# Token mixing of the last two units' gates moved from the weights to VectorE

### What does this kernel compute?

```python
x_prev = jnp.concatenate([jnp.zeros((B, 1, C), x.dtype), x[:, :-1, :]], axis=1)
xr = mu_r * x + (1.0 - mu_r) * x_prev
xk = mu_k * x + (1.0 - mu_k) * x_prev
r = jax.nn.sigmoid(jnp.einsum('btc,dc->btd', xr, W_r))
k = jnp.einsum('btc,dc->btd', xk, W_k)
k_act = jnp.square(jax.nn.relu(k))
out = r * jnp.einsum('btc,dc->btd', k_act, W_v)
...
x = x + _layernorm(_L0_attn_ref(_layernorm(x), ...))
x = x + _layernorm(_L0_ffn_ref(_layernorm(x), ...))
```

### What was edited?

For units 14 and 15, t is centred and scaled on VectorE (`scale_t_vector`) instead of scaled on ScalarE. Once the transposed tokens are copied to SBUF, VectorE forms their difference from the previous token (`mix_difference`) and from it the mixed tokens of the gates (`mix_gates`), in ring buffers that are free by then. `gates` of these units then runs one product per tile with the plain weights instead of two. The keys stay as they were (`MIX_KEYS` is empty). The other calls keep their order.

```diff
+T_ON_VECTOR = (14, 15)
+MIX_GATES = (14, 15)
+MIX_KEYS = ()
...
-            square_k(11); copy_tT(12); tanh_r(11); scale_f(8); relu_k(12); copy_tT(13); square_k(12); scale_t(14)
-            tanh_r(12); scale_f(9); relu_k(13); copy_tT(14); square_k(13); scale_t(15); tanh_r(13); scale_f(10)
+            square_k(11); copy_tT(12); tanh_r(11); scale_f(8); relu_k(12); copy_tT(13); square_k(12)
+            tanh_r(12); scale_f(9); relu_k(13); copy_tT(14); square_k(13); tanh_r(13); scale_f(10)
...
+            def scale_t_vector(u):
+                dve.wait_ge(t_scale, u + 1)
+                after(dve, tT_ready, u - D + 1)
+                for j in range(TILES):
+                    last = v_.scalar_tensor_tensor(tile(t_scaled[u % D], j), xa(u, j), t_raw[:, u * TILES + j, 1:2],
+                                                   col(t_r, u, j).to_broadcast([P, P]), ALU.subtract, ALU.mult)
+                last.then_inc(ts_vector_ready, 1)
...
+            def mix_difference(u):
...
+                dve.wait_ge(tT_copied, u + 1)
+                v_.tensor_tensor(by_halves(xn[u % D]), tsT[u % D][:, :, 1:SEQ + 1], tsT[u % D][:, :, 0:SEQ],
+                                 ALU.subtract).then_inc(mix_differences, 1)
+
+            def mix_gates(u):
+
+                dve.wait_ge(mix_differences, mixed_units.index(u) + 1)
+                v_.scalar_tensor_tensor(by_halves(xn_pow[u % D]), by_halves(xn[u % D]), mu_cols[:, 0:1],
+                                        tsT[u % D][:, :, 0:SEQ], ALU.mult, ALU.add).then_inc(gate_mixed, 1)
...
-            t_stats_of(15); gate(12); f_stats_of(12); gate_fused(); stats_fused(); shift_fused(); centre_fused()
+            t_stats_of(15); scale_t_vector(14); gate(12); scale_t_vector(15); f_stats_of(12); mix_difference(14); mix_gates(14); gate_fused(); stats_fused(); shift_fused(); centre_fused(); mix_difference(15); mix_gates(15)
             add_f_late(11); add_fused(); subtract_y_mean(); gate(14)
...
             def gates(u):
...
+                if u in MIX_GATES:
+                    pe.wait_ge(gate_mixed, MIX_GATES.index(u) + 1)
+                    for j in range(TILES):
+                        last = t_.matmul(tile(ps_r, j), tile(xn_pow[u % D], j), w_rk_T[:, 0, :], start=True, stop=True)
+                    last.then_inc(r_ready, 1)
+                    return
```

More of the change, by code:

```diff
@@ L117, in sandwich @@
         f_scaled, out_ready, out_ready_late, stored = (sem(n) for n in ("f_scaled", "out_ready", "out_ready_late", "stored"))
+        ts_vector_ready, mix_differences, gate_mixed, key_mixed = (sem(n) for n in (
+            "ts_vector_ready", "mix_differences", "gate_mixed", "key_mixed"))
         v_half = sem("v_half")
@@ L648, in add_fused, with by_halves, mix_keys @@
                 last.then_inc(out_fused, 1)
+            def scale_t_vector(u):
[5 more added lines that the diff above has]
+                last.then_inc(ts_vector_ready, 1)
+            mixed_units = sorted(set(MIX_GATES) | set(MIX_KEYS))
+            def by_halves(t):
+                return t[:].rearrange("p (q l) -> p q l", l=SEQ)
+            def mix_difference(u):
+                if u == mixed_units[0]:
+                    dve.wait_ge(s_mu, 16 * 2)
+                    dve.wait_ge(xn_pow_ready, UNITS)
+                    dve.wait_ge(prefix_ready, UNITS)
+                    dve.wait_ge(xT_ready, UNITS)
+                dve.wait_ge(tT_copied, u + 1)
[5 more added lines that the diff above has]
+                                        tsT[u % D][:, :, 0:SEQ], ALU.mult, ALU.add).then_inc(gate_mixed, 1)
+            def mix_keys(u):
+                dve.wait_ge(mix_differences, mixed_units.index(u) + 1)
+                v_.scalar_tensor_tensor(by_halves(conv_scaled[u % D]), by_halves(xn[u % D]), mu_cols[:, 1:2],
+                                        tsT[u % D][:, :, 0:SEQ], ALU.mult, ALU.add).then_inc(key_mixed, 1)
             def subtract_y_mean():
                 dve.wait_ge(last_y_mean, 1)
-                dve.wait_ge(ts_ready, UNITS - len(T_ON_POOL))
+                dve.wait_ge(ts_vector_ready, T_ON_VECTOR.index(LAST) + 1)
                 dve.wait_ge(t_stats, UNITS)
@@ L840, in transpose_t @@
                     pe.wait_ge(ts_pool_ready, T_ON_POOL.index(u) + 1)
+                elif u in T_ON_VECTOR:
+                    pe.wait_ge(ts_vector_ready, T_ON_VECTOR.index(u) + 1)
                 else:
-                    pe.wait_ge(ts_ready, u + 1 - sum(v < u for v in T_ON_POOL))
+                    pe.wait_ge(ts_ready, u + 1 - sum(v < u for v in T_ON_POOL + T_ON_VECTOR))
                 after(pe, tT_copied, u)
@@ L854, in keys @@
                 k_out = ps_k[:].rearrange("p (q l) -> p q l", l=SEQ)
+                if u in MIX_KEYS:
+                    pe.wait_ge(key_mixed, MIX_KEYS.index(u) + 1)
+                    t_.matmul(ps_k[:], w_rk_T[:, 1, :], conv_scaled[u % D][:], start=True, stop=True).then_inc(k_ready, 1)
+                    return
                 t_.matmul(k_out, mixed_T[:, 2, :], tsT[u % D][:, :, 1:SEQ + 1], start=True, stop=False)
```

### What does the profiler show before the change?

The page is one execution under the profiler, slowest core; times in us unless marked ns, Lnnn a source line. Parts: engine busy times, 40 slices in busy tenths (PEclk is TensorE's granted clock), DMA queues, the critical chain, the costliest instruction groups (busy, mean ns, idle before and its releaser), DMA issues.

```text
span 148.5 us, 3239 instructions
## 1 busy us (share of the span) xinstructions
PE 135.5 (91%) x950; PEld 116.0 (78%) x950; DVE 130.8 (88%) x372; ACT 129.6 (87%) x388; POOL 127.5 (86%) x176
## 2 busy tenths in 40 slices
PE   6778888989999999999999999999999999999910
PEld 6667787876988799797979797988887887777900
DVE  0989999999999988999997999998999899339981
ACT  4878999799699999979779999959998988999940
POOL 4599999998989988989896998978999899978282
PEclk9999999999999999999999999999999999999995
DMA  3999900000000002000200002200200200424524
GB/s 89 235 328 272 299 22 0 0 2 0 0 4 0 0 0 77 0 2 0 75 0 0 0 4 71 73 0 7 71 2 0 71 4 0 141 68 138 152 72 141
DMA packets 18705, 8.99 MB, mean 61 GB/s; under 512 B 1536, under 2 KB 18688, under 8 KB 18688
## 3 DMA queue, kind: packets, MB, share of 16 engines
q1 hardware_dynamic: 17840, 8.52, 19.7%
q10 hardware_dynamic: 848, 0.26, 0.7%
HBM read 4.59 MB, written 4.19 MB: 59 GB/s over the span
## 4 chain that ended last, share of the span: by engine, by line
PE 73%; POOL 17%; DVE 4%; DMA 2%; issue 1%; POOLq 1%; ACT 0%
PE ps_k L855 9%; PE ps_k L856 9%; PE ps_r L867 9%; PE ps_r L866 9%; PE ps_tv L876 9%; PE ps_z L833 7%; POOL x_r L227 5%; POOL xn_pow L236 5%; PE ps_tv L846 5%; PE ps_prefix L813 4%; PE ps_z L834 4%; PE ps_xT L805 3%; PE ps_prefix L819 2%; PE ps_prefix L815 2%; DMA a_col<-in_A_param 2%
## 5 line engine op out<-in xcount | busy, mean ns | idle before, releaser
L370 ACT ACTIVATE xn<-x_all,x_bias,x_r 128x128 f32<-128x128 f32 x64 | 26.4, 499 | 1.1 <-POOL x_bias L218 0.6
L867 PE MATMUL ps_r<-mixed_T,tsT 128*128 128x128 f32 x128 | 24.7, 275 | 0.0
L866 PE MATMUL ps_r<-mixed_T,tsT 128*128 128x128 f32 x128 | 24.7, 275 | 0.0
L833 PE MATMUL ps_z<-pv_T,gelu 128*128 128x128 f32 x128 | 22.1, 275 | 0.0
L426 ACT ACTIVATE f_normal<-f,out_bias,yf_r 128x128 f32<-128x128 f32 x48 | 19.8, 493 | 1.5 <-POOL out_bias L285 1.5
L236 POOL TENSOR_TENSOR xn_pow<-xn,pow_token 128x512 f32<-128x512 f32 x16 | 20.3, 1273 | 0.0
L866 PEld LDWEIGHTS ps_r<-mixed_T,tsT 128*128 128x128 f32 x128 | 19.5, 192 | 0.5 <-issue 0.5
L833 PEld LDWEIGHTS ps_z<-pv_T,gelu 128*128 128x128 f32 x128 | 19.4, 191 | 0.5 <-issue 0.5
L389 ACT ACTIVATE junk<-ps_z 128x128 f32<-128x128 f32 x64 | 16.7, 280 | 3.2 <-PE ps_z L834 3.2
L867 PEld LDWEIGHTS ps_r<-mixed_T,tsT 128*128 128x128 f32 x128 | 19.4, 192 | 0.0
L834 PE MATMUL ps_z<-ident,xnT 128*128 128x128 f32 x64 | 17.4, 273 | 0.0
(11 more groups left out here) (112 smaller groups left out, 360.1 us busy)
## 6 DMA issues: line engine op xcount, KB each, us to landing
out_x<-x_all SPq DMA_DIRECT2D x15, 256.0 KB, 2.2
x_all<-in_x SPq DMA_DIRECT2D x7, 512.0 KB, 6.0
x_all<-in_x SPq DMA_DIRECT2D x2, 128.0 KB, 2.8
x_all<-in_x SPq DMA_DIRECT2D x1, 256.0 KB, 3.2
out_x<-x_all SPq DMA_DIRECT2D x1, 128.0 KB, 1.8
out_x<-x_all ACTq DMA_DIRECT2D x1, 128.0 KB, 1.9
w_pv<-in_W_proj ACTq DMA_DIRECT2D x1, 64.0 KB, 2.6
w_pv<-in_W_v ACTq DMA_DIRECT2D x1, 64.0 KB, 4.5
```

The lines of the kernel that those rows point to most:

```text
L370: last = a_.activation(tile(xn[u % D], j), xa(u, j), ACT.Identity, bias=col(x_bias, u, j), scale=col(x_r, u, j))
L833: t_.matmul(tile(ps_z[u % 3], j), tile(gelu[u % D], j), pv_T[:, 0, :], start=True, stop=False)
L866: t_.matmul(tile(ps_r, j), tsT[u % D][:, q, l + 1:l + 1 + P], mixed_T[:, 0, :], start=True, stop=False)
L867: last = t_.matmul(tile(ps_r, j), tsT[u % D][:, q, l:l + P], mixed_T[:, 1, :], start=False, stop=True)
```

### What were the times without the change?

| | |
|---|---|
| time, median of 3 runs | 150.51 us (150.22 to 150.79) |
| the profiled execution | 150.25 us, its span 148.5 us |
| TensorE busy | 135.5 us (91%) |
| VectorE busy | 130.8 us (88%) |
| ScalarE busy | 129.6 us (87%) |
| GpSimd busy | 127.5 us (86%) |
| chain that ended last | TensorE 73%, GpSimd 17%, VectorE 4% |

### Faster or slower?

Slower: a run takes 0.93% more time than it did.

The changed kernel takes 151.70 us (median of 6 runs, 151.4 to 152.85) against 150.47 us for the kernel before; the ratio is 1.0093, 95% interval 1.0066 to 1.012. The profiled execution took 151.64 us, its span is 149.9 us, 1.4 us above that of before.

The account below looks back on a forecast made before the run. The prediction took VectorE's gate of unit 14 to set the end: 1.40 us of new calls less 0.27, 0.17 and 0.16 gives 0.80, so 150.51 + 0.80 = 151.3 us, range 150.6 to 152.1.

Parts of the forecast that it names:

- TensorE's saving: TensorE's gates of units 14 and 15: about 0.9 us saved each, not on the chain behind unit 14's gate.
- Two new calls for unit 15: VectorE ahead of unit 14's gate: a difference and a multiply-add on x512, estimated to add 1.40 us.
- the idle time before the late addition of unit 11: VectorE's idle stretch before that addition: filled by the new calls, giving back 0.27 us.
- the wait of the add of unit 13: VectorE after the late addition: part of the add's delay judged a wait, giving back an estimated 0.17 us.
- The mixing of unit 14 and the scalings of t: VectorE before unit 13's gate: these calls fall into 3.35 us of idle time and cost nothing.
- the gate of unit 13 even starts 0.16 us sooner: VectorE: that gate no longer waits for a tanh behind ScalarE's scaling of unit 15, worth about 0.16 us.
- The scalings of t cost nothing: VectorE: both scalings fit into the 3.35 us idle before unit 13's gate, at no cost.
- Behind the gate of unit 14 everything is released by it: After VectorE's gate of unit 14: every step follows it, so the end moves by the same 0.80 us.
- The way to a smaller loss: Mixing calls on VectorE, operands all in SBUF, take about 0.45 us each instead of 0.70; time 150.8 us.

### Why was the prediction right, and where it was not?

The prediction was 151.3 us, 0.8 us slower; the kernel measured 151.70 us, 1.23 us slower than the kernel before beside it. The direction and its main cause were right: the change trades 1.8 us of TensorE's products for calls on VectorE, and at the end VectorE, not TensorE, holds the path. That path runs through VectorE's gate of unit 14, the call that multiplies that unit's values by their gates.

The main cause of the slower time is the mixing of unit 15: its difference and multiply-add take 1.38 us of VectorE ahead of the gate of unit 14. With unit 15 alone mixed that gate came 0.74 us late and the kernel took 151.40 us against 150.36. The second cause is the mixing of unit 14, which ran against GpSimd. With unit 14 alone mixed the gate came 0.37 us late and the kernel took 150.97 us. How late that gate came is counted from VectorE's last statistics of t, since the part ahead of them differs by up to half a microsecond between traces. In the changed kernel it came 1.21 us late and the end 1.25 us. The two parts add up in the gate (1.11 of 1.21 us) but not in the times, 1.04 and 0.61 us longer apart against 1.23 together. With unit 15 alone 0.42 us of the trace's slip lies ahead of those statistics; the rest of these differences is open.

Step by step:

- TensorE's saving is not on the path behind the gate of unit 14. Right within the span. In the changed kernel TensorE stands 1.88 us waiting for that gate. With TensorE's shorter products and the scalings of t alone, without the mixing, the recorded span stayed at 148.4 to 148.8 us, where the kernel before has 148.5 to 148.8. That kernel's time was nevertheless 0.8 us longer, outside the span, from a cause that stays open.
- Two new calls for unit 15 take 1.40 us, and the idle time before the late addition of unit 11 (0.27) and the wait of the add of unit 13 (0.17) come back. Right: the calls take 1.38 us; the late addition came 1.00 us later from the gate of unit 13 than before, so about 0.38 came back, and then 0.18. That the first is larger fits the trace without mixing, where that idle time is 0.37 us.
- The mixing of unit 14 and the scalings of t fall into 3.35 us of idle VectorE and cost nothing, and the gate of unit 13 even starts 0.16 us sooner. This step failed, for the mixing of unit 14. It counted idle time as free and took each call at its length alone. The multiply-add of unit 14 reads two tensors in SBUF and began at 131.33 us, when GpSimd had just begun its additions of units 8 and 9 at 131.32. It took 1.81 us instead of 0.75, and the gate of unit 13 began 0.39 us later than before. The mixing cannot begin much sooner, since the transposed tokens are copied until 130.5 us, and so it fills the last of the idle time. With these two additions cut to four columns the same call took 0.75 us, the gate of unit 13 waited 0.48 us for TensorE, and the gate of unit 14 was 0.74 us late instead of 1.21. The term was put at -0.16 us and measured +0.39, which is 0.55 us; the other terms came out 0.14 us better than put (0.12 in the two returns, 0.02 in the calls), and the 0.41 us left are what separates the predicted 0.80 from the trace's 1.21. The trace of before could have warned: VectorE's subtraction of four tiles that ran beside a GpSimd addition took 1.88 us, and one of the same form that did not took 0.86.
- The scalings of t cost nothing. Right: with them alone the kernel took 150.49 against 150.36 us (ratio 0.9999 to 1.0017), though that of unit 14 took 1.79 us. It lay in another idle stretch than the 3.35 us, one of 1.44 us before the gate of unit 12. The gate of unit 13 was then 0.11 us sooner than before, near the 0.16 expected.
- Behind the gate of unit 14 everything is released by it. Right for this change, where the end moved by 1.25 us and the gate by 1.21. But it is not the only bound: in the changed kernel with that gate put 1.8 us sooner in VectorE's list the end came only 0.47 us sooner, as the halves of unit 15 stood behind the same sum of VectorE's calls.
- The way to a smaller loss was that the mixing calls, all in SBUF, take 0.45 us each. No row of the trace before had a call of that kind and size; for unit 15 they took 0.68 and 0.75.

That two inputs in SBUF matter is in the Trainium skill, page "SBUF — State Buffer", section "Who interferes with whom": a VectorE instruction with two SBUF inputs contends with a GpSimd instruction that reads SBUF, and one of the two stands still. The traces agree for the additions: the multiply-add took 0.75 us without and 1.81 us beside them. Of the additions, the first kept its 1.27 us and the second took 1.71, which reads as VectorE standing still first and GpSimd after it. For GpSimd's roots, which read SBUF as well, they do not: beside one of 1.63 us the mixing kept its length. A call that reads one of its two tensors from PSUM does not show it: in the changed kernel the gate of unit 13 ran at 133.06 us beside the second addition and took 0.68 us.

### What carries over to other kernels?

Before work is moved from one busy engine to another, look at which of the two holds the last stretch: here TensorE was 91% busy and on the chain until the last 10 us, and yet 1.8 us less of it was worth nothing in the span. Idle time of VectorE is free only at the price that a call has there: look at what GpSimd does in the same microseconds, and price an SBUF-only call from a row that ran beside such work. Here the trace of before had one, VectorE's subtraction of 1.88 us that takes 0.86 elsewhere. A bound that is taken away uncovers the next: here the sum of VectorE's calls stood half a microsecond behind the gate of unit 14.

### What did the runs show of the hardware?

- In the changed kernel GpSimd's root over 128x8 lasted 1.63 us (136.21 to 137.84 us) and did not stretch the mixing beside it: the difference took 0.68 us at 136.85, as much as any other call of its size. Its addition over 128x512 stretched the multiply-add by 1.06 us. So the length of GpSimd's instruction does not say whether it stops VectorE.
- Two tensors in SBUF are not needed for it: in the kernel before, a VectorE subtraction of a column from one 128x128 tile in SBUF took 1.30 us instead of 0.28 beside such an addition.
- It works the other way as well: GpSimd's subtraction over 128x8 that began at 130.86 us, beside VectorE's difference, took 0.50 us instead of 0.21. In all four traces in which unit 14 was mixed, GpSimd's first addition then began 0.01 us ahead of the multiply-add. It seems that the difference, by holding up that subtraction, lines the two up; no run tests this.
- Two kernels had 2.5 and 2.7 us outside the recorded span in the median: the changed one with the gate of unit 14 put sooner, and the one with TensorE's shorter products and no mixing. The other kernels have 1.75 to 1.96. The span alone would have called the second of them unchanged; its time was 0.5% longer than that of the kernel before.
